# A Mamba and expert layer stack: GpSimd adds pairs of state products in one chunk, and small VectorE chains are split and moved to PSUM

## What was changed

Five things are changed together.
- For chunk 0 (`PRE = (0,)`) the states go in pairs: POOL weighs both, then adds the first state's product to the second's in SBUF, and PE adds up only the sum. The DVE scan that reuses the first state's buffer waits for that addition too.
- The `dt`, `states` and router operations keep one operand in a PSUM bank (the bank of `xd` or of `gate`, which is claimed for longer), `xd` is a matmul with 128 instead of 64 weight columns, of which 64 are zero, and the router has 24 instead of 23 operations.
- Each operation of these chains, and each convolution tap, is a side step of its own.
- The norms' aggregation waits for its own statistics, without the small memset.
- The whole table AT and the assignment of banks are new (not shown in full).

```diff
+PRE = (0,)
-ROUTE_OPS, SETUP_DVE, SETUP_ACT = 23, 20 + CI, 2
+ROUTE_OPS, SETUP_DVE, SETUP_ACT = 24, 21 + CI, 2
...
+def first_of_pair(a):
+    return a % CI in PRE and a // CI % 2 == 0
+def second_of_pair(a):
+    return a % CI in PRE and a // CI % 2 == 1
+def count(which, a):
+    per_unit = sum(which(k) for k in range(SUBS))
+    return sum(which(k) for k in range(a % SUBS)) + a // SUBS * per_unit
+def sums(a):
+    return a - count(first_of_pair, a)
+def joins(a):
+    return count(second_of_pair, a)
...
 # PE, add_up
-                if s == 0:
+                if first_of_pair(a):
+                    return
+                if second_of_pair(a):
+                    pe.wait_ge(*paired.of(U, joins(a + 1)))
+                elif s == 0 or first_of_pair(a - 1):
                     pe.wait_ge(*weighted.of(U, b + 1))
                 for k in range(TILES):
                     last = mm(y[c][:, tok(k)], h[:, b % NX, s, tok(k)], ident, start=False,
...
 # POOL, weigh
                 g_.tensor_tensor(h[:, b % NX], h[:, b % NX], row, ALU.mult).then_inc(weighted.sem, 1)
+                for s in range(NG):
+                    a = NG * b + s
+                    if second_of_pair(a):
+                        mine, other = h[:, b % NX, s, :], h[:, (a - CI) // NG % NX, (a - CI) % NG, :]
+                        pool.wait_ge(*weighted.of(U, b + 1))
+                        g_.tensor_tensor(mine, mine, other, ALU.add).then_inc(paired.sem, 1)
...
 # DVE, scan
-                    dve.wait_ge(*summed.of(U, NG * (b + 1 - NX)))
+                    dve.wait_ge(*summed.of(U, sums(NG * (b + 1 - NX))))
+                    for k in range(NG * (b - NX), NG * (b + 1 - NX)):
+                        if first_of_pair(k):
+                            dve.wait_ge(*paired.of(U, joins(k + CI + 1)))
...
 # DVE, the norms' statistics
-                    dve.wait_ge(*stat.of(unit, before + TILES))
-                    v.memset(spare[:, 0:1], 0.0)
                     for k in range(TILES):
+                        dve.wait_ge(*stat.of(unit, before + k + 1))
                         v.bn_aggr(own[1][:, k, :], own[0][:, k, :]).then_inc(stat.sem, 1)
...
 # DVE, one tap of a convolution in a side step
-            def taps0(m, first, last):
+            def tap0(m, t):
                 bank = BANK[f"xz{m}"]
                 def step(W):
-                    if first == 0:
+                    if t:
+                        dve.wait_ge(*taps0_dve.of(W, (TAPS0 - 1) * m + t))
+                    else:
                         dve.wait_ge(*tap0_act.of(W, m + 1))
-                    for t in range(first, last):
-                        if t:
-                            dve.wait_ge(*taps0_dve.of(W, (TAPS0 - 1) * m + t))
-                        v.scalar_tensor_tensor(halves(T[bank][:, :]), convin0[:, :, t:t + L], cw0[:, m, t:t + 1],
-                                               halves(T[bank][:, :]), ALU.mult, ALU.add).then_inc(taps0_dve.sem, 1)
+                    v.scalar_tensor_tensor(halves(T[bank][:, :]), convin0[:, :, t:t + L], cw0[:, m, t:t + 1],
+                                           halves(T[bank][:, :]), ALU.mult, ALU.add).then_inc(taps0_dve.sem, 1)
...
 # DVE, the head of the router
-                then(v.tensor_scalar(r_score, r_score, 0.5, 0.5, ALU.mult, ALU.add))
-                s3 = r_s.rearrange("p (k e) -> p k e", e=E)
-                then(v.tensor_tensor(s3, r_score.rearrange("p (k e) -> p k e", e=E),
-                                     gbias.unsqueeze(1).broadcast_to([128, TILES, E]), ALU.add))
+                v.scalar_tensor_tensor(per_token(p_s), per_token(tanh), 0.5, bias, ALU.mult, ALU.add).then_inc(route_dve.sem, 1)
+                v.scalar_tensor_tensor(per_token(r_s), per_token(tanh), 0.5, bias, ALU.mult, ALU.add).then_inc(route_dve.sem, 1)
...
 # DVE, one of nine steps of the states
+            def states5(V):
+                p_x = xd_parts()[3]
+                dve.wait_ge(*states_dve.of(V, 6))
+                v.tensor_tensor(p_x, p_x, s_ds, ALU.mult).then_inc(states_dve.sem, 1)
```

More of the change, by code:

```diff
@@ L215, in build, with xd_parts, routing @@
         stats4, mv4, rstd4 = sb("stats4", [128, TILES, 6]), sb("mv4", [128, TILES, 2]), sb("rstd4", [128, 1, TILES])
-        s_x, s_e, s_dt, s_ds, s_k, s_p, s_v = (small[0:64, i, :] for i in range(7))
+        s_ds, s_dt, s_k, s_p, s_v = (small[0:64, i, :] for i in range(5))
         s_t = s_dt
[L220 to L223, removed]
+        def xd_parts():
+            bank = T[BANK["xd"]]
+            return bank[64:96, :], bank[96:128, :], bank[0:64, 0:L], bank[0:64, L:2 * L]
+        r_cw, r_s, r_m = (gt_[:, TILES * E * i:TILES * E * (i + 1)] for i in range(3))
+        r_g, r_off = (gt_[:, 96 + 16 * i:112 + 16 * i] for i in range(2))
+        r_rank, r_gt = gt_[:, 128:160], small[:, 1, 0:TILES * E * E]
+        def routing():
+            bank, n = T[BANK["gate"]], TILES * E
+            tanh, s, m, m1 = (bank[:, n * i:n * (i + 1)] for i in range(1, 5))
+            g, rank = (bank[:, 160 + 16 * i:176 + 16 * i] for i in range(2))
+            return tanh, s, m, m1, g, rank, bank[:, 192:192 + TILES], bank[:, 256:256 + TILES * E * E]
         y = [ctx.enter_context(nc.psum_tensor(f"y{c}", [128, TOK], F32)) for c in range(CI)]
@@ L276, in build @@
         weighted = Signal("weighted", BLOCKS)
[L277 removed]
+        paired = Signal("paired", joins(SUBS))
+        summed = Signal("summed", sums(SUBS))
         diag_in = Signal("diag_in", CI)
@@ L294, in build @@
         pad_dve = Signal("pad_dve", 1)
-        tap1_act, taps1_dve = Signal("tap1_act", CI), Signal("taps1_dve", CI * (TAPS1 - 1))
+        tap1_act, taps1_dve = Signal("tap1_act", CI), [Signal(f"taps1_dve{m}", TAPS1 - 1) for m in range(CI)]
         conv1_act = Signal("conv1_act", 2 * CI)
@@ L780, in xd @@
                     rows, cols = slice(32 * b, 32 * b + 32), slice(b * L, (b + 1) * L)
-                    f(s_e[rows], src[0:32, cols], ACT.Abs, bias=b_dt[rows]).then_inc(xd_act.sem, 1)
-                    f(s_x[rows], src[0:32, cols], ACT.Identity, bias=b_dt[rows]).then_inc(xd_act.sem, 1)
-                    f(s_ds[rows], src[32:64, cols], ACT.Identity, bias=b_ds[rows]).then_inc(xd_act.sem, 1)
+                    f(p_e[rows], dt_raw[:, cols], ACT.Abs, bias=b_dt[rows]).then_inc(xd_act.sem, 1)
+                    f(p_x[rows], dt_raw[:, cols], ACT.Identity, bias=b_dt[rows]).then_inc(xd_act.sem, 1)
+                    f(s_ds[rows], ds_raw[:, cols], ACT.Identity, bias=b_ds[rows]).then_inc(xd_act.sem, 1)
                 act.wait_ge(*xd_act.of(V, 6))
-                f(s_e, s_e, ACT.Exp, scale=-1.0).then_inc(xd_act.sem, 1)
+                f(p_e, p_e, ACT.Exp, scale=-1.0).then_inc(xd_act.sem, 1)
             def xd_log(V):
+                p_e = xd_parts()[2]
                 act.wait_ge(*xd_act.of(V, 7))
-                f(s_dt, s_e, ACT.Ln, bias=1.0).then_inc(xd_act.sem, 1)
+                f(s_dt, p_e, ACT.Ln, bias=1.0).then_inc(xd_act.sem, 1)
             def decay_step(V):
-                act.wait_ge(*dt_dve.of(V, 2))
-                f(s_x, s_dt, ACT.Exp, scale=-1.0).then_inc(decay_act.sem, 1)
-                f(s_e, s_dt, ACT.Exp, scale=-0.5).then_inc(decay_act.sem, 1)
+                p_dt, p_x = xd_parts()[2:]
                 act.wait_ge(*dt_dve.of(V))
+                f(p_x, p_dt, ACT.Exp, scale=-1.0).then_inc(decay_act.sem, 1)
                 f(s_p, s_k, ACT.Exp, scale=-1.0).then_inc(decay_act.sem, 1)
-                f(s_t, s_dt, ACT.Tanh, scale=0.5).then_inc(decay_act.sem, 1)
+                f(s_t, p_dt, ACT.Tanh, scale=0.5).then_inc(decay_act.sem, 1)
                 f(s_k, s_k, ACT.Tanh, scale=0.5).then_inc(decay_act.sem, 1)
+                f(p_dt, p_dt, ACT.Exp, scale=-0.5).then_inc(decay_act.sem, 1)
             def gate(V):
                 act.wait_ge(*gate_pe.of(V))
-                f(r_score, T[BANK["gate"]][:, 0:TILES * E], ACT.Tanh, scale=0.5).then_inc(gate_act.sem, 1)
+                f(routing()[0], T[BANK["gate"]][:, 0:TILES * E], ACT.Tanh, scale=0.5).then_inc(gate_act.sem, 1)
             def cw_transpose(V):
@@ L1023, in pad, with tap1 @@
                 v.memset(convin1[:, :, :, 0:TAPS1 - 1], 0.0).then_inc(pad_dve.sem, 1)
-            def taps1(m):
+            def tap1(m, t):
                 bank = BANK[f"w_in{m}"]
                 def step(V):
-                    dve.wait_ge(*tap1_act.of(V, m + 1))
-                    dve.wait_ge(*pad_dve.of(V))
-                    for t in range(TAPS1 - 1):
-                        if t:
-                            dve.wait_ge(*taps1_dve.of(V, (TAPS1 - 1) * m + t))
-                        v.scalar_tensor_tensor(halves(T[bank][:, :]), convin1[:, m, :, t:t + L], cw1[:, m, t:t + 1],
-                                               halves(T[bank][:, :]), ALU.mult, ALU.add).then_inc(taps1_dve.sem, 1)
+                    if t:
+                        dve.wait_ge(*taps1_dve[m].of(V, t))
+                    else:
```

(190 more changed lines are left out.)

39 lines of the change are left out of this document (13 added, 26 removed), and 87 rows, old and new, of tables (AT, BANK).

## The program it belongs to

```python
# Mamba: conv of 7 taps, then 32 states per channel
def step(h, inp):
    dA_t, dBx_t, C_t = inp
    h = dA_t * h + dBx_t
    y = einsum('bdn,bn->bd', h, C_t)          # the sum over 32 states
# second layer: conv of 4 taps, then
dt = softplus(x_act @ W_dt + b_dt);  a = exp(-dt);  bterm = ds * exp(-dt / 2)
v = at * carry + bt                           # scan over tokens
us = exp(-k * dt) * v + bterm * expm1(-k * dt) / denom
# router of the experts
scores = sigmoid(x2 @ gate_weight.T);  s = scores + gate_bias
# the best 2 of 4 groups by the sum of their two scores, the best 2 experts in them
w = w / (w.sum(-1, keepdims=True) + 1e-06)
```

## Where the time went without the edit

| | |
|---|---|
| median of 3 runs | 6632.82 us (6628.2 to 6634.16) |
| the profiled execution's own time, and its span | 6630.88 us, 6629.1 us |
| ACT busy | 5550.8 us (84%) |
| POOL weighing, 1536 of 128x1024 | 3618.2 us, 2367 ns each |
| DVE scans, 3072 of 128x512 | 3643.3 us, 1209 ns each |
| PE fills (D), 12288 matmuls | 1897.1 us |
| chain that ended last | PE 68%, DVE 14%, ACT 12%, issue 4%, POOL 2% |
| granted TensorE clock, mean | 0.972 |

### Profiler output for the unedited kernel

One profiled execution on the slowest core, in us unless ns is written; L12 is line 12 of the kernel. 1 busy time (PEld: TensorE's weight loads), 2 busy tenths in 40 slices (PEclk: granted clock), 3 DMA queues, 4 the chain that ended last, 5 costly groups with the idle time before them and its releaser, 6 DMA issues.

```text
span 6629.1 us, 104510 instructions
## 1 busy us (share of the span) xinstructions
PE 6153.1 (93%) x37468; PEld 4720.3 (71%) x37468; DVE 5641.9 (85%) x7927; ACT 5550.8 (84%) x9861; POOL 4959.6 (75%) x2790
## 2 busy tenths in 40 slices
PE   5889999999999999999999999999999999999987
PEld 3667777777777767777777777767777767777764
DVE  4788888888888889888889888889888888888883
ACT  4888888888888888888888888888888888888871
POOL 3777788777888777788777877777878777877772
PEclk8999999999999999999999999999999999999998
DMA  2111111111111111111111111111111111111110
GB/s 63 49 49 56 50 61 58 58 55 54 51 61 59 58 52 55 52 60 58 55 56 53 56 56 61 56 53 52 58 57 61 56 53 51 58 59 58 55 57 21
DMA packets 131266, 364.36 MB, mean 55 GB/s; under 512 B 14016, under 2 KB 30816, under 8 KB 130528
## 3 DMA queue, kind: packets, MB, share of 16 engines
q1 hardware_dynamic: 130656, 357.47, 16.2%
q0 software_dynamic: 96, 0.20, 0.0%
HBM read 342.22 MB, written 15.40 MB: 54 GB/s over the span
## 4 chain that ended last, share of the span: by engine, by line
PE 68%; DVE 14%; ACT 12%; issue 4%; POOL 2%; DMA 1%; DVEq 0%; SPq 0%; POOLq 0%; ACTq 0%
PE D L669 16%; PE y L684 15%; PE T L554 15%; DVE h L1220 7%; PE T L437 4%; PE T L622 4%; ACT sT L931 3%; PE T L542 3%; DVE T L1173 3%; ACT decay L920 3%; PE T L592 2%; DVE T L1034 1%; PE T L602 1%; PE y L678 1%; PE T L430 1%
## 5 line engine op out<-in xcount | busy, mean ns | idle before, releaser
L1369 POOL TENSOR_TENSOR h<-h,c_rep 128x1024 f32<-128x1024 f32 x1536 | 3618.2, 2367 | 866.2 <-DVE h L1220 861.0
L1220 DVE TENSOR_TENSOR_SCAN h<-decay,D 128x512 f32<-128x512 f32 x3072 | 3643.3, 1209 | 646.4 <-PE D L669 631.1
L920 ACT ACTIVATE decay<-delta,w 128x510 f32<-128x510 f32 x3072 | 2195.2, 715 | 308.8 <-DVE h L1220 305.3
L931 ACT ACTIVATE sT<-duT,Bt 128x384 f32<-128x384 f32 x4096 | 2377.0, 605 | 23.4 <-PE D L669 18.3
L669 PE MATMUL D<-w,sT 128*128 128x128 f32 x12288 | 1897.1, 278 | 201.0 <-ACT sT L931 106.0
L684 PEld LDWEIGHTS y<-w,h 128*128 128x128 f32 x12288 | 1488.1, 143 | 576.9 <-issue 471.4
L684 PE MATMUL y<-w,h 128*128 128x128 f32 x12288 | 1885.5, 277 | 12.3 <-POOL h L1369 12.1
L669 PEld LDWEIGHTS D<-w,sT 128*128 128x128 f32 x12288 | 1435.3, 143 | 294.1 <-ACT sT L931 139.2
L554 PE MATMUL T<-xeT,w 96*128 96x512 f32 x2304 | 1113.3, 607 | 2.8 <-DVE hid L1150 1.4
L554 PEld LDWEIGHTS T<-xeT,w 96*128 96x128 f32 x2304 | 406.0, 195 | 346.7 <-issue 333.5
L1173 DVE SCALAR_TENSOR_TENSOR T<-convin,w,T 128x512 f32<-128x512 f32 x576 | 429.4, 746 | 22.8 <-ACT T L835 11.3
(11 more groups left out here) (173 smaller groups left out, 6386.2 us busy)
## 6 DMA issues: line engine op xcount, KB each, us to landing
c_rep<-c_dram SPq DMA_DIRECT2D x512, 512.0 KB, 3.7
crep<-cw_dram SPq DMA_DIRECT2D x256, 256.0 KB, 3.5
result<-xe SPq DMA_DIRECT2D x32, 384.0 KB, 2.6
w<-in_p SPq DMA_DIRECT2D x1, 2745.0 KB, 22.3
w<-in_p SPq DMA_DIRECT2D x1, 2711.5 KB, 9.5
c_dram<-rows SPq DMA_DIRECT2D x32, 64.0 KB, 1.6
tokc<-tok_dram SPq DMA_DIRECT2D x64, 3.0 KB
h<-in_fold SPq DMA_DIRECT2D x1, 672.0 KB, 23.7
```

Source lines behind the costliest of these rows:

```text
L920: f(halves(decay[:, a % NA, :])[:, :, 1:], halves(delta[:, U.parity, c, :])[:, :, 1:], ACT.Exp, scale=a_neg[:, c, n:n + 1]).then_inc(decay ...
L931: last = f(sT[:, n % NS, k, :], duT[:, U.parity, k, :], ACT.Copy, scale=Bt[:, U.parity, k, n:n + 1])
L1220: v.tensor_tensor_scan(h[:, b % NX, s, :], decay[:, a % NA, :], D[a % ND][:, :], 0.0, ALU.mult, ALU.add).then_inc(scanned.sem, 1)
L1369: g_.tensor_tensor(h[:, b % NX], h[:, b % NX], row, ALU.mult).then_inc(weighted.sem, 1)
```

## A guess before measuring

The prediction took PE to be the limiting engine: 6633 - 314 (y matmuls) - 20 (shorter DVE chains) = 6299 us, plus 130 us returning as waits, gave 6430 us, range 6320 to 6550.

## On the chip

Run time went down by 1.1%.

The changed kernel takes 6560.25 us (median of 4, 6557.93 to 6562.91) against 6631.59 us: a ratio of 0.9893 with a 95% interval of 0.9876 to 0.9910. That is 71 us faster, where about 200 us had been forecast; the time lies above the forecast range (6320 to 6550 us).

A forecast was written before the change was run, and what follows sets the result against it.

The forecast's parts named there:

- PE sets much of the pace: PE, busy 6153.1 of 6629.1 us and idle 476 us, was taken as the limiting engine.
- POOL has room: POOL: most of 512 additions, about 652 us, can go into its 861.0 us idle time waiting for scans.
- the sign: Whole kernel: faster, with a chance of 0.89, against 0.03 for the same and 0.08 for slower.
- the shorter DVE chains: DVE: shorter uninterrupted chains release fills sooner, perhaps 20 us.
- first term of the sum: PE's y matmuls: 2048 fewer at 153 ns of busy time each, 314 us less.
- the last term: Coupled in-order loop of PE, POOL, DVE and ACT: about 40% of the gain, 130 us, comes back as waits.
- The forecast's rival: POOL's additions run in series with scan, weighing and summing: 60% of 652 us, 391 us, reaches the path; slower, chance 0.08.

## Afterwards

### Why the prediction was wrong in size

The forecast was 6430 us, about 200 us faster; measured were 71 us (6560.25 against 6631.59 us). That PE sets much of the pace, that POOL has room, and the sign were right. The main cause of the measured outcome: the pairing freed 224 us of PE's stream and only 67 us of them reached the end, because PE alone is the bound only in some stretches of a unit. In the others the scan, ScalarE or POOL stands close behind or already ahead, and the freed time turns into waits.

Against the forecast's own sum, about 133 us are missing: 90 are the price of the removed matmuls, 27 the share that comes back as waits, about 17 the shorter DVE chains.

- **The price of what was removed (first term of the sum) was too high.** The forecast took 314 us, the y matmuls' busy time divided by their count. By the starts of successive groups, the four matmuls of one add_up hold PE's stream for 0.437 us, so 512 of them are 224 us. The busy time of a small group (0.60 us) contains an end that overlaps with the next group and isn't freed. This is the largest part of the miss.
- **The share that comes back (the last term) was too low.** The forecast let 40%, 130 us, return as waits. Undoing the pairing alone gave 6627.3 us, so the pairing is worth 67 of 224 us: 70%, 157 us, was lost. Counting every PE matmul from its start to the next start, at most the usual spacing of its kind (doubled in low clock stretches), the stream held 5872 us without pairs and 5685 us with them, 187 us less; the gaps grew from 712 to 835 us. So 224 us became 187, as slower clock took about 37, and another 123 went into gaps.
- **The clock.** Without pairs the profiled run had 266 us at 1.2 GHz, with them 375 us (mean granted clock 0.980 and 0.972). About half of the 109 us more lies in the first 430 us, 41 us between 430 and 6280 us, the rest at the end. In the middle the lower level mostly follows waits for ScalarE: at one place PE waited 3.97 us with pairs and ran its next group in 1.11 us, where without pairs it had waited 3.52 us and took 0.66 us. This wasn't in the forecast. That the longer waits are what lowers the clock further is read from the traces, not tried.
- **That POOL would pay for the additions from its idle time was right.** They took 1273 ns each against 1274 forecast. Its wait for scans was 1215.9 us with the new order and no pairs and 560.9 us with them. Leaving the additions out brought 28 us with PE's freed stream and 15 us with the full one, of 652 us of added work.
- **That shorter DVE chains would bring 20 us was not borne out.** New table, split chains and PSUM operands without the pairing gave 6627.3 against 6630.3 us, a ratio of 0.9996, which is no difference clear of noise. DVE lost about 169 us of busy time in it, and nothing measurable of it reached the end. The forecast read the cost of waiting for the predecessor from a tap's duration, 746 ns against 672 ns of a gate. The duration hardly moved (735 ns), but the distance from a tap's start to the next start fell from 763 to 640 ns.
- **The forecast gave the new table no term of its own, and the pairing can't do without a fitting order.** With the old table and old chains the pairing made the kernel 474 us slower (7104.4 us): PE waited 111 us for one POOL norm (1.7 us before), 82 us for weighing (12.1) and 82 us for another POOL step (7.5), and the mean granted clock fell to 0.936. The forecast's rival, that the additions run in series with scan, weighing and sum, with 6710 us, is nearer to this run, and still short of it.

No one engine takes the freed time. Halving the decays took 570 us from ScalarE and moved the changed kernel by 57 us; with it the pairing was worth 82 us. Scanning three quarters took 739 us from VectorE and moved it by 96 us; with it the pairing was worth 95 us. One unit was cut into twelve stretches of eight scans. In each of the first five PE was busy all through without pairs. One of these gave all of the PE time freed in it, 0.87 us; the other four gave 0.05 to 0.20 of 0.44 us. With the shorter scan two of these four gave 0.43 and 0.44 us, and with half of the decays a third gave 0.43 us, so there the scan and ScalarE had held the time. The stretch with ScalarE's table loads became 0.95 us longer, with half of the decays 0.48 us, with the shorter scan 0.44 us. That the table loads and the small activations around them cause this last loss is read from the trace; moving them wasn't tried. Nor were the new table and the split chains tried apart.

### What to carry to other kernels

Price a removed group of pipelined matmuls by the distance of starts, not by busy time. Then cut the period into stretches and count the saving only where no other engine stands close behind. A busy row doesn't show this: in four stretches PE was busy all through and gave back less than half of what was freed. Making one other engine lighter and measuring the saving again shows it, stretch by stretch. With all engines between 83% and 91% busy, 30% of the freed time remained here. When work moves between in-order engines, the static order has to move with it: the same exchange cost seven times its gain on the old order.

### What the runs showed of the hardware

- POOL's busy share rose from 75% to 85% and neither DVE's scan (1209 and 1210 ns) nor PE's fill groups at full clock (0.44 us) slowed down. The scan has one operand in SBUF and one in PSUM, and the Trainium skill, "SBUF — State Buffer", Who interferes with whom, says that a DVE instruction with at most one SBUF input, outside the two-port modes, doesn't contend with GpSimd; the trace agrees.
- The router's first operation in the kernel before, a tensor_scalar in SBUF, took 1404 ns on average for 32 columns, where the later ones of its size took 180 ns. In 31 of the 32 units it ended 36 to 40 ns behind the end of the POOL multiplication that was running when it began; in the last unit, where POOL was idle, it took 181 ns. From the kernel before:

```profile
3017.63 2.35 POOL L1369 TENSOR_TENSOR h<-h,c_rep 128x1024 f32<-128x1024 f32 x1 [1.19 <-DVE h L1220]
3018.58 1.44 DVE L1105 TENSOR_SCALAR gt_<-gt_ 128x32 f32<-128x32 f32 x1
```

  The same section of that page says that tensor_scalar can take the port pair that DVE shares with GpSimd, and that the later one waits for the whole instruction of the other; these rows agree. In the changed kernel its place is taken by two operations that read PSUM, at 175 and 180 ns.
- The rows of single shapes show the other side: the 64x256 tensor_scalar took 284 ns in SBUF and 399 ns in PSUM, and the reciprocal of that size 1718 and 1732 ns. Neither became shorter with its operand in PSUM.
- Two points of size each give slopes: an activation of 510 columns took 714 ns and of 254 columns 501 ns, 0.83 ns a column on about 290 ns; a scan of 512 took 1210 ns and of 384 took 948 ns, 2.05 ns a column on about 162 ns.
